# Single PSUM banks in two rings of three for logits and shifted products of an attention and mixture-of-experts kernel

**Trace summary.** How to read it: one execution, slowest core, us unless ns; L and a number is a source line. 1 busy time by engine, 2 the same in 40 slices (tenths; PEclk the granted TensorE clock), 3 DMA queues, 4 the chain that set the end, 5 groups by cost and what they waited for, 6 DMA issues and landing times. The chain is left out here.

```text
span 377.7 us, 9848 instructions
## 1 busy us (share of the span) xinstructions
PE 326.1 (86%) x3416; PEld 262.1 (69%) x3416; DVE 222.6 (59%) x579; ACT 166.5 (44%) x363; POOL 177.5 (47%) x206
## 2 busy tenths in 40 slices
PE   7999999899999999999989849979999999994000
PEld 6756686677878777778778745459999999992000
DVE  6685555635967858687845332025665656651597
ACT  1522566545676657565654211005545545542000
POOL 4652520024363486716263677405666766676000
PEclk9999999989999999999999969989999999998555
DMA  7999999999672012313122249779999877722995
GB/s 203 368 400 383 317 230 229 229 383 384 219 250 86 23 65 85 135 36 108 64 89 74 94 150 331 243 227 335 313 396 327 255 233 222 228 99 99 373 423 203
DMA packets 54169, 84.16 MB, mean 223 GB/s; under 512 B 5730, under 2 KB 48075, under 8 KB 53104
## 3 DMA queue, kind: packets, MB, share of 16 engines
q1 hardware_dynamic: 46960, 64.44, 53.5%
q0 software_dynamic: 7168, 19.17, 13.5%
HBM read 42.41 MB, written 42.99 MB: 226 GB/s over the span
## 5 line engine op out<-in xcount | busy, mean ns | idle before, releaser
L940 DVE TENSOR_REDUCE qp<-psS 128x4 f32<-128x1024 f32 x64 | 78.3, 1223 | 45.5 <-PE psS L577 44.6
L796 ACT ACTIVATE probs<-psST 128x1024 f32<-128x1024 f32 x64 | 65.7, 1026 | 44.4 <-PE psST L593 42.2
L1250 POOL DMA_INDIRECT slots<-rows,idx x64 | 63.1, 987 | 46.0 <-issue 23.9
L1309 POOL DMA_INDIRECT terms<-ye,xe x64 | 62.2, 972 | 43.8 <-issue 41.4
L593 PE MATMUL psST<-qq,kbd 32*128 32x128 f32 x1024 | 75.6, 285 | 0.7 <-issue 0.5
L577 PE MATMUL psS<-kbd,qq 32*128 32x512 f32 x256 | 73.1, 647 | 0.4 <-ACT qq L771 0.2
L593 PEld LDWEIGHTS psST<-qq,kbd 32*128 32x128 f32 x1024 | 63.6, 188 | 10.4 <-issue 6.6
L708 PE MATMUL psS<-wgu,xeT 128*128 (+1 forms) x256 | 53.5, 332 | 0.1
L708 PEld LDWEIGHTS psS<-wgu,xeT 128*128 128x128 f32 x256 | 41.3, 195 | 0.4 <-DVE xeT L1120 0.3
L1120 DVE COPY xeT<-psS 128x256 f32<-128x256 f32 x64 | 27.1, 424 | 23.2 <-PE psS L701 21.1
L862 ACT ACTIVATE ye<-psST,xe 128x256 f32<-128x256 f32 x64 | 30.3, 474 | 22.0 <-PE psST L720 21.7
(11 more groups left out here) (168 smaller groups left out, 447.1 us busy)
## 6 DMA issues: line engine op xcount, KB each, us to landing
slots<-zrow SPq DMA_DIRECT2D x1, 12288.0 KB, 38.5
xe<-slots SPq DMA_DIRECT2D x64, 192.0 KB, 3.8
wgu<-in_L_ffn_gate_up_proj SPq DMA_DIRECT2D x24, 384.0 KB
terms<-zrow SPq DMA_DIRECT2D x8, 1024.0 KB, 11.1
fin<-terms SPq DMA_DIRECT2D x8, 1024.0 KB, 11.8
wd<-in_L_ffn_down_proj SPq DMA_DIRECT2D x4, 1536.0 KB, 23.4
wgu<-in_L_ffn_gate_up_proj SPq DMA_DIRECT2D x2, 1536.0 KB, 14.2
slots<-rows,idx POOLq DMA_INDIRECT x64
```

The costliest lines, as they stand in the source:

```text
L796: act.activation(probs[:, n % 2, p * 4 * N:(p + 1) * 4 * N], psST[:], ACT.Exp, scale=SCALE).then_inc(exp_done, 1)
L940: dve.tensor_reduce(qp[:, b % 2, t, :].rearrange("p (h r) -> p h r", r=HROWS)[:, first:first + 4, HD], psS[p][:].rearrange("p (h k) -> p h ...
L1250: pool.indirect_dma_start(out=slots, out_offset=bass.IndirectOffsetOnAxis(ap=idx[:, u % 2, n:n + 1], axis=0), in_=rows[:, u % 2, :], in_of ...
L1309: pool.indirect_dma_start(out=terms, out_offset=bass.IndirectOffsetOnAxis(ap=xe[:, e % RING, ID + e:ID + e + 1].bitcast(U32), axis=0), in_ ...
```

**Timings so far.**

| What | Value |
| --- | --- |
| median of 3 runs | 376.0 us (375.92 to 377.23) |
| the profiled execution: time, span | 379.53 us, 377.7 us |
| TensorE busy | 326.1 us, 86% |
| VectorE busy | 222.6 us, 59% |
| ScalarE busy | 166.5 us, 44% |
| GpSimd busy | 177.5 us, 47% |
| TensorE, VectorE, ScalarE busy in 80 to 200 us | 19.6, 14.5, 12.6 us of each 20 |
| mean granted TensorE clock | 0.941 of full speed |

**Task.**

```python
q = rope((layernorm(x) @ Wq).reshape(b, n, 32, 8), pos)
k, v = split(ctx @ Wkv);  k = rope(k, pos)
w = softmax(einsum('bqhd,bkhd->bhqk', q, k) * scale)
x = x + tanh(g_xattn) * (einsum('bhqk,bkhd->bqhd', w, v) @ Wout + bout)
probs = softmax(layernorm(x) @ router_weight.T);  topw, topi = top_k(probs, 8)
ye = (silu(g) * u) @ down_proj        # per expert, on the rows scattered to it
x = x + tanh(g_ffn) * sum_k(topw * ye[topi])
```

**Change tried.** The six banks of psS and psST become six buffers of one bank. Three form a ring for the logits, three a ring for the shifted products; an item has four units of two heads, and unit u uses bank u % 3 of either ring. Maxima and exponentials are taken one unit at a time: twice as many instructions of half the width, each with its own semaphore step. The order of TensorE's work stays, as do the small jobs; these and the experts' buffers get other names for the same number of banks.

```diff
-        psS = [psum(f"psS{i}", [P, 4 * N], F32) for i in range(TB)]
-        psST = psum("psST", [P, 4 * N], F32)
+        ring = [psum(f"ring{i}", [P, 2 * N], F32) for i in range(6)]
+        ringS, ringT = ring[0:3], ring[3:6]
...
             def logits(n, p):
...
-                need(pe, max_done, 2 * n + p - 1)
                 for i in range(PAIR):
+                    unit = 4 * n + 2 * p + i
                     mine = quad_rows(p, i)
-                    pe.matmul(psS[p][:, i * 2 * N:(i + 1) * 2 * N], qq[mine, 2 + n % 2, :],
+                    need(pe, max_done, unit - 2)
+                    pe.matmul(ringS[unit % 3][:], qq[mine, 2 + n % 2, :],
...
             def shifted(n, p):
...
-                need(pe, exp_done, 2 * n + 1 - p)
+                first = 4 * n + 2 * (1 - p)
+                need(pe, exp_done, first - 1)
...
-                            here = i * 2 * N + h * N + kc * P
-                            ins = pe.matmul(psST[:, here:here + P], kbd[mine, slot, h, kc * P:(kc + 1) * P],
+                            here = h * N + kc * P
+                            ins = pe.matmul(ringT[(first + i) % 3][:, here:here + P], kbd[mine, slot, h, kc * P:(kc + 1) * P],
...
             def expo(n, p):
-                half = 2 * n + 1 - p
-                act.wait_ge(st_full, 2 * (half + 1))
-                if p == 1:
-
-                    need(act, pv_done, n - 1)
-                act.activation(probs[:, n % 2, p * 4 * N:(p + 1) * 4 * N], psST[:], ACT.Exp, scale=SCALE).then_inc(exp_done, 1)
+                for i in range(PAIR):
+                    unit = 4 * n + 2 * (1 - p) + i
+                    r = PAIR * p + i
+                    act.wait_ge(st_full, unit + 1)
+                    if p == 1 and i == 0:
+
+                        need(act, pv_done, n - 1)
+                    act.activation(probs[:, n % 2, r * 2 * N:(r + 1) * 2 * N], ringT[unit % 3][:], ACT.Exp,
+                                   scale=SCALE).then_inc(exp_done, 1)
...
             def row_max(n, p):
...
-                dve.wait_ge(s_full, 2 * (2 * n + p + 1))
-                first = 8 * o + 4 * p
-                dve.tensor_reduce(qp[:, b % 2, t, :].rearrange("p (h r) -> p h r", r=HROWS)[:, first:first + 4, HD],
-                                  psS[p][:].rearrange("p (h k) -> p h k", h=4), AX.X, ALU.max,
-                                  negate=True).then_inc(max_done, 1)
+                for i in range(PAIR):
+                    unit = 4 * n + 2 * p + i
+                    first = 8 * o + 4 * p + 2 * i
+                    dve.wait_ge(s_full, unit + 1)
+                    dve.tensor_reduce(qp[:, b % 2, t, :].rearrange("p (h r) -> p h r", r=HROWS)[:, first:first + 2, HD],
+                                      ringS[unit % 3][:].rearrange("p (h k) -> p h k", h=2), AX.X, ALU.max,
+                                      negate=True).then_inc(max_done, 1)
```

More of the change, by code:

```diff
@@ L240, in flamingo @@
         ps_ot = psO[:, P:2 * P]
-        bank_xT = [psS[0][:, 0:2 * N], psS[0][:, 2 * N:4 * N]]
-        bank_gu = [psS[1][:, 0:2 * N], psS[1][:, 2 * N:4 * N]]
+        bank_xT, bank_gu, bank_y = ring[0:2], ring[2:4], ring[4:6]
         bank_hT = [psO, psX]
-        bank_y = [psST[:, 0:2 * N], psST[:, 2 * N:4 * N]]
         x_in, x_rest_in, ctx_in, ctx_rest_in = sem("x_in"), sem("x_rest_in"), sem("ctx_in"), sem("ctx_rest_in")
@@ L349, in flamingo @@
         assert len(use) == len(USES)
[L352 to L355, removed]
+        banks = {**{i: ring[i][:] for i in range(6)}, "O": psO[:], "X": psX[:]}
+        first_homes = {("kv0", 0): 3, ("kv1", 0): 4, ("xnT", 0): 0, ("q", 0): 1, ("KK", 0): 3, ("KK", 1): 4, ("KK", 2): 5,
+                       ("KK", 3): 2}
         home, after, freed, filled, group_in, counts = {}, {}, {}, {}, {}, {"act": 0, "dve": 0}
@@ L528, in do @@
                         mb, mt, mo, mu = place_of(b - 1)
-                        pe.wait_ge(max_done, 2 * b)
+                        pe.wait_ge(max_done, 4 * b)
                         last = pe.transpose(to[:, 0:P], qp[:, mb % 2, mt, mo * P:(mo + 1) * P], identf[:])
@@ L600, in pv @@
                 b, t, o, u = place_of(n)
-                pe.wait_ge(exp_done, 2 * n + 2)
+                pe.wait_ge(exp_done, 4 * n + 4)
                 need(pe, normed, n)
@@ L631, in step @@
                 if n < AHEAD_ST:
-                    warm(3, psST)
+                    warm(3, ringT[0])
                 if n > ITEMS:
-                    warm(2, psS[0])
+                    warm(2, ring[0])
                 if mid is not None:
@@ L649, in step @@
                 if n < AHEAD_ST:
-                    warm(3, psST)
+                    warm(3, ringT[0])
                 if n >= ITEMS:
-                    warm(2, psS[0])
+                    warm(2, ring[0])
                 for job in second_jobs(n):
                     do(*job)
-            warm(8, psST)
+            warm(8, ringT[2])
             do("ctxT", 0)
-            warm(4, psST)
+            warm(4, ringT[2])
             pe.wait_ge(wkv_in, 16)
@@ L661, in _ @@
             do("kv1", 0)
-            warm(3, psST)
+            warm(3, ringT[2])
             do("xnT", 0)
-            warm(4, psST)
+            warm(4, ringT[2])
             pe.wait_ge(wq_in, 16)
             do("q", 0)
-            warm(6, psST)
+            warm(6, ringT[2])
             pe.wait_ge(small_in, 64)
@@ L686, in _ @@
                 do(*job)
-                warm({"attnT": 2, "wout": 6, "rank": 4, "ynT": 2, "logit": 8}[job[0]], psS[0])
-            warm(22, psS[0], 2 * N)
+                warm({"attnT": 2, "wout": 6, "rank": 4, "ynT": 2, "logit": 8}[job[0]], ring[0])
+            warm(22, ring[0], 2 * N)
             pe.wait_ge(xa_free, counts["act"])
```

**Outcome.** The edit cost 2.5% of the run time.

The changed kernel takes 386.6 us (median of 4 runs, 383.9 to 392.6) where the kernel before took 376.2 us beside it (375.9 to 377.2): the ratio is 1.0248, 95% interval 1.0191 to 1.0306. It is slower, by 10.4 us in the medians.

The account below looks back on a forecast made before the run. Attention was taken as bound by TensorE's ordered products waiting for exponentials, and by a second loop through the maxima. Of 12 us recovered, 5.6 us kept less 2.4 us lost gave 3 us net: 373.0 us, range 367.5 to 379.5.

Parts of the forecast that it names:

- The wait for the exponentials becomes shorter: Attention, shifted products: released 0.43 us earlier, recovering about 0.2 of 0.25 us per pair, or 12 us.
- A second loop, over the maxima, the normalisation and the copy of the turned queries, eats most of a gain of 12 us.: Attention, before the product with the values: half of 32 steps lose 0.15 us each, the others keep some 0.35 us.
- The split adds 0.15 us per maximum and 0.16 us per exponential.: Attention: two half maxima of about 0.69 us replace 1223 ns; the second exponential piece ends 0.16 us later.
- The net is 3 us over attention.: Attention in all: 5.6 us kept in one half of the steps, 2.4 us lost in the other.
- The ring of three asks for the first maximum of the preceding pair; VectorE usually waits for TensorE there, so I give it nothing.: Attention, logits' buffers: the tighter wait for a maximum was expected to cost nothing.
- The stages behind follow the end of attention one for one.: After attention: the later stages were expected to shift by as much as the end of attention.
- The way to the other side that the prediction named: Attention: VectorE falls behind, the ring stalls logits, 0.15 plus 0.1 us in each of 32 steps, 384 us; slower 0.22.

**Why the prediction was wrong.**

The prediction was 373.0 us, 3 us faster, range 367.5 to 379.5. It is outside and on the wrong side: 386.6 us, ratio 1.0248 (1.0191 to 1.0306).

The main cause that the runs show is a single wait before the first item is done. With three banks instead of four for the logits, the fourth logits product of item 0 has to wait for the first maximum, and VectorE at that moment still clears the padding of the values (its first maximum starts at 22.60 us). TensorE runs two narrow products one after the other, with 0.44 us of idling between, and its granted clock falls from 2.4 to 1.2 GHz at about 25 us and stays there for 17 us in the first trace. Item 0 is then 7.9 us late, and 6.7 us of it are left at item 31. Four runs show it. The kernel before, given that one wait (and its first maximum in two halves, to have something to wait for), had the same fall and item 0 8.5 us late. The changed kernel with four banks for items 0 to 2 only, and rings after, was level with the kernel before by its ratio (0.9986, interval 0.9918 to 1.0054). With the wait kept, but filled with 2.05 us of full-width matmuls, the clock held, and item 0 came 23.9 us after the first logits instead of 30.3 us (22.2 us in the kernel before). And in the changed kernel run again the clock fell again, this time for 7 us, with item 0 25.6 us after the first logits.

By the lateness of the items this is all of the 6.8 us between the first two traces, though in the kernel before with the added wait only 4.5 of its 8.5 us were left at items 8 and 27. It is not all of the difference of the medians. The four kernels whose start was cured (the fourth product in a free bank; four banks for items 0 to 2; the split alone on the old buffers; the wait filled) have medians of 380.6 to 383.3 us over all their runs, still 3.3 to 6.0 us above the kernel before on the same chip, where the changed kernel was 10.4 us above it the first time and 7.2 us the second.

The Trainium skill, "TensorE: Matmul & The Clock Gate", What's actually happening, says of the clock: "the default state is throttled, and activity releases the throttle". The traces agree in part. With full-width work in the place of the wait the clock of 20 to 30 us was 1.00, with the wait 0.71 to 0.76. But the busy time that a trace records does not tell which it will be: TensorE was 9.56 us busy of 10 where the clock fell and 9.58 us in the kernel before, where it held at 1.00; and once at half, it stayed there through a stretch recorded as 10.00 of 10 us busy.

Step by step:

- *The wait for the exponentials becomes shorter* (shifted products released 0.43 us earlier). Right in kind. At the same place in the order (item 17) the logits start at 145.00 us and the shifted products at 145.26, 0.26 us later instead of 0.77, and the step is 5.49 us instead of 5.91 long. TensorE of the changed kernel there, with the exponentials that end in the meantime:

```profile
144.52 1.08 ACT L797 ACTIVATE probs<-ring 128x512 f32<-128x512 f32 x2 [0.73 <-PE ring L592]
...
145.00 0.70 PE L575 MATMUL ring<-kbd,qq 32*128 32x512 f32 x2
145.26 0.49 PE L592 MATMUL ring<-qq,kbd 32*128 32x128 f32 x4
```

- *A second loop, over the maxima, the normalisation and the copy of the turned queries, eats most of a gain of 12 us.* The loop is there, its size is not shown. Between 87 and 197 us the product with the values waited for that copy nine times in the changed kernel, where it had been twice in the kernel before:

```profile
PE psO L611 <- ACT qq L780: 2.0, 9, 0.4
```

(what waited, for whom: us in total, times, longest; in the kernel before the total for this copy is 0.3.) That is 1.7 us more. That 12 us would have been won without it, no run shows: against the split alone on the old buffers, the rings gave 2.4 us in 19 items, 4.0 us in 32.

- *The split adds 0.15 us per maximum and 0.16 us per exponential.* Oversized. A half maximum takes 686 ns by the page, but a pair of them ends 1.29 us after its start, against 1.21 to 1.23 us for the whole one, and a pair of exponentials 1.08 to 1.09 against 1.02 us. With the split alone, on the old buffers, items 8 to 27 took 0.8 us longer in all.

- *The net is 3 us over attention.* The sum holds for the steady stretch, though its terms are not confirmed one by one: items 8 to 27 take 98.74 us instead of 100.33, 1.6 us for 19 items, which is 2.7 us for 32. This is not where the kernel was lost.

- *The ring of three asks for the first maximum of the preceding pair; VectorE usually waits for TensorE there, so I give it nothing.* This is the step that failed: a term put at nothing for all items, from stretches in mid-attention. There it nearly holds: the weight loads of the logits waited 3.9 us for maxima between 87 and 197 us, instead of 1.5, and the stretch as a whole did not become longer. In item 0 it does not hold: VectorE is behind, TensorE waits 0.44 us for it, and with the clock that follows item 0 comes 7.9 us late. The way to the other side that the prediction named (VectorE behind, the ring stalls the logits in each of 32 steps, 384 us) had the right wait, in one item and not in 32, and its price came through the clock and not through 0.25 us a step.

- *The stages behind follow the end of attention one for one.* Right: 6.7 us at item 31, 7.0 us at the first transpose of the experts (256.41 against 249.42 us), 6.8 us at the end.

The same page of the Trainium skill, A second HAM failure mode: psum-queue depth-cycling, reports another kernel in which going round PSUM banks made short idlings between groups of matmuls, often enough for the clock to swing. Here the rings as such do not do it; in the changed kernel, between 100 and 120 us:

```profile
100.00:120.00 20.00, 18.06 (x303) 14.65 (x302) 16.97 (x47) 13.15 (x33) 10.24 (x11) 1.00 0.36 121
```

TensorE is idle for 1.9 of 20 us, and the clock stays at 1.00.

What is open: the rest of the medians' difference. The traces of the four kernels with the start cured have a late stretch at half clock, of 7 to 10 us, which the first traces of the kernel before and of the changed one have not; items 27 to 31 take 24.3 to 25.8 us in them, against 21.1 and 21.6 us. The kernel before with the wait added had one of 17 us, the changed kernel run again one of 3.4 us. In all six the clock falls within 2.5 us of the same wait, of 1.0 to 1.1 us, for rows of VectorE behind the last item's logits. The two kernels whose clock held there wait as long (1.05 and 1.01 us). So neither the rings nor the split is needed for a late fall, and the wait alone does not decide it. Whether the finer waits make such falls more frequent can't be said with one or two traces for each kernel. The changed kernel with only the fourth product of item 0 moved to a free bank stayed 1.1% slower (1.0063 to 1.0152), though its start was that of the kernel before. Nor was it separated whether the 0.44 us of idling or the narrow products one after the other let the clock go at the start: the filled wait changes both. Idling alone is not enough, as TensorE idles 0.8 us before 19 us in all eight traces and the clock stays at 1.00.

**What to carry to other kernels.**

When a buffer is taken from an engine, look for the first item as well as for the steady state: the engine that frees the buffer may still be at its setup work, and one missing bank in one item made that item 7.9 us late here in one trace and 3.4 us in another, while the change was worth 1.6 us in 19 items after it. A wait of less than half a microsecond on TensorE is to be priced by what the granted clock does next; if it can't be taken away, matmuls without use in its place may be cheaper (2.05 us of them brought the first item 6.5 us forward against the first trace, 1.7 us against the second). Splitting an instruction in two is priced by the end of the pair in the timeline, not by twice the mean of one.

**What was not expected of the hardware.**

- Two halves in a row overlap: VectorE, 128x512 reductions of 686 ns each by the page, end 1.27 to 1.29 us after the first starts; ScalarE, two of 598 ns end after 1.08 to 1.09 us. The whole instructions took 1.21 to 1.23 and 1.02 us.
- After a wait of 0.44 us in the middle of two 32-row products, the clock went to half 1 to 2 us later, in three of three traces, while TensorE was recorded as 9.56 us busy of 10; the kernel before, 9.58 us busy in that stretch, kept its clock. It stayed there for 17, 17 and 7 us, although TensorE was then recorded as busy all the time (10.00 of 10 us).
- Two waits of 0.19 us, in item 1 of the changed kernel with the fourth product of item 0 in a free bank, did not make it fall (1.00 between 20 and 30 us).
- The same wait of 1.05 us in the same code, late in attention, was followed by 17 us at half clock in the kernel before with the added wait, and by none in the kernel before.
